# Softmax probabilities transposed on TensorE as 32-bit words, each holding two bf16 values

### Which function is being tuned?

```python
xn = _layernorm(x, axis=-1)
q, k, v = (xn @ W).reshape(b, s, 16, 128)        # for Wq, Wk, Wv
scores = jnp.einsum('bqhd,bkhd->bhqk', q, k)
diff = pos[:, None] - pos[None, :]
mask = (diff < 0) | (diff >= 2048)
scores = jnp.where(mask[None, None], -jnp.inf, scores)
attn = jax.nn.softmax(scores / np.sqrt(128), axis=-1)
ctx = jnp.einsum('bhqk,bkhd->bqhd', attn, v).reshape(b, s, 2048)
s = ctx @ Wo
g = _silu(_L0_ffn_ref(xn, L0_ffn_W_g, L0_ffn_W_u, L0_ffn_W_d))
x = x + s * g
```

### What was edited?

ScalarE now writes key c and key c + 1152 of a query next to each other, so that 128 x 128 words of 32 bits hold two blocks of keys; the row is padded from 2176 to 2304 keys, with a fill of PSUM once at the start so that the padding's exponential is zero. TensorE transposes nine blocks of such words, seen as f32, against an f32 identity, in parts of 4, 4 and 1. The copies out of PSUM read every second bf16 value and write the two halves as two contiguous blocks. The values' matmuls address the blocks in the new order; their number and shape are unchanged.

```diff
--- before.py
+++ after.py
@@ -24,6 +24,8 @@
 FC = 64
 NQT = 128
 KEYS = 2176
+PAIRS = 9
+PW = 2 * 128 * PAIRS
 NCORES = 8
 SCALE = 1.0 / float(np.sqrt(np.float32(128.0)))
 LN_EPS = 1e-5
@@ -51,10 +53,10 @@
 def kh_col(s):       return ATT + s * 3072
 def qh_col(s):       return ATT + 6144 + s * 1024
 def vh_col(s):       return ATT + 8192 + s * 3072
-def p_col(s):        return ATT + 14336 + s * KEYS
-def pt_col(s):       return ATT + 18688 + s * KEYS
-def ev_col(s):       return ATT + 27392 + s * 2048
-def cx_col(s):       return ATT + 31488 + s * 512
+def p_col(s):        return ATT + 14336 + s * PW
+def pt_col(s):       return ATT + 18944 + s * PW
+def ev_col(s):       return ATT + 28160 + s * 2048
+def cx_col(s):       return ATT + 32256 + s * 512
 
 CBC = xn_col(12)
 def h_col(hc):       return CBC + 2048 + hc * 1024 if hc < NRES else (CBC if hc < 32 else ATT - 2048) + (hc - NRES) * 1024
@@ -125,7 +127,12 @@
 LASTC = 14
 
 
-PARTS = [(0, 8), (8, 16), (16, 17)]
+PARTS = [(0, 4), (4, 8), (8, 9)]
+
+
+def pt_at(r):
+
+    return 256 * (r % PAIRS) + 128 * (r // PAIRS)
 
 
 def beside_projections():
@@ -233,6 +240,7 @@
     wd = nc.dram_tensor("wd", [FC, 128, 2048], F32, kind="ExternalInput").ap()
     masks_in = nc.dram_tensor("masks", [128, 4224], BF16, kind="ExternalInput").ap()
     ident_in = nc.dram_tensor("ident", [128, 128], BF16, kind="ExternalInput").ap()
+    identf_in = nc.dram_tensor("identf", [128, 128], F32, kind="ExternalInput").ap()
     out_hbm = nc.dram_tensor("out", [T, D], F32, kind="ExternalOutput").ap()
 
     d_xq = nc.dram_tensor("d_xq", [8, 128, 2048], BF16, kind="Internal").ap()
@@ -249,10 +257,11 @@
             return stk.enter_context(nc.sbuf_tensor(name, shape, dt))
         def sem(name):
             return stk.enter_context(nc.semaphore(name))
-        AR = sb("AR", [128, 98304], BF16)
+        AR = sb("AR", [128, 98816], BF16)
         MASK = sb("MASK", [128, 4224], BF16)
         SIL = sb("SIL", [128, 2 * 512], F32)
         IDN = sb("IDN", [128, 128], BF16)
+        IDF = sb("IDF", [128, 128], F32)
         bn6 = sb("bn6", [128, 3 * 24], F32)
         bn2 = sb("bn2", [128, 3 * 2], F32)
         cols = sb("cols", [128, 3 * 10], F32)
@@ -262,9 +271,15 @@
         PAV = stk.enter_context(nc.psum_tensor("pav", [128, 512], F32))
         PA = [stk.enter_context(nc.psum_tensor(f"pa{i}", [128, 512], F32)) for i in range(2)]
         BANK = [SC[:, i * 512:(i + 1) * 512] for i in range(5)] + [PAV[:], PA[0][:], PA[1][:]]
-        PT = PAV[:].bitcast(BF16)
         XQT = SIL[:].bitcast(BF16)
         EDGE = MASK[:, 3072:4224].rearrange("p (t n) -> p t n", n=128)
+
+        def halves(n):
+
+            return PAV[:, 0:n * 128].bitcast(BF16).rearrange("p (i q e) -> p i e q", i=n, e=2)
+
+        def apart(v):
+            return v.rearrange("p (i e q) -> p i e q", e=2, q=128)
 
         def f32(c0, n):
             return AR[:, c0:c0 + 2 * n].bitcast(F32)
@@ -292,6 +307,7 @@
         s_mask = sem("s_mask")
         s_w = {WA: sem("s_wa"), WB: sem("s_wb"), WX: sem("s_wx")}
         s_id = sem("s_id")
+        s_idf = sem("s_idf")
         s_xqs = sem("s_xqs")
         s_xqt = sem("s_xqt")
         s_evst = [sem(f"s_evst{i}") for i in range(2)]
@@ -330,6 +346,7 @@
 
         s_s = sem("s_s")
         s_mx = sem("s_mx")
+        s_fill = sem("s_fill")
         s_exp = sem("s_exp")
         s_nrm = sem("s_nrm")
         s_t = sem("s_t")
@@ -414,7 +431,7 @@
                         if b < 4:
                             e.wait_ge(s_ev0, UNIT0 - 3 + b)
                         else:
-                            e.wait_ge(s_tne, 2 * CT)
+                            e.wait_ge(s_fill, 1)
                     mm = e.matmul(SC[:, b * 512:b * 512 + n], AR[:, q0:q0 + 128], AR[:, c0:c0 + n],
                                   start=True, stop=True)
                 mm.then_inc(s_s, 1)
@@ -451,26 +468,38 @@
                     e.wait_ge(s_pt, 3 * j + part)
 
             def transpose_p(j, part):
+
                 r0, r1 = PARTS[part]
                 if part == 0:
                     e.wait_ge(s_nrm, j + 1)
+                if j == 0 and part == 0:
+                    e.wait_ge(s_idf, 16)
                 bank_free(j, part)
-                transpose_block(PT, p_col(j % 2) + r0 * 128, r1 - r0).then_inc(s_t, 1)
+                words = f32(p_col(j % 2), 128 * PAIRS)
+                for i in range(r0, r1):
+                    tr = e.transpose(PAV[:, (i - r0) * 128:(i - r0 + 1) * 128],
+                                     words[:, i * 128:(i + 1) * 128], IDF[:])
+                tr.then_inc(s_t, 1)
 
             def values(p):
                 h, t0 = p // 4, 2 * (p % 4)
                 e.wait_ge(s_pt, 3 * (2 * p + 2))
                 if p % 4 == 0:
                     e.wait_ge(s_vl[h % 2], 16 * (h // 2 + 1))
-                pt = AR[:, pt_col(2 * (p % 2)):pt_col(2 * (p % 2)) + 2 * KEYS].rearrange("p (r n) -> p r n", n=128)
+
+                c0 = pt_col(2 * (p % 2))
                 for r in range(1, 17):
                     v0 = vh_col(h % 2) + (t0 + r) * 128
-                    e.matmul(PAV[:, 0:256], AR[:, v0:v0 + 128], pt[:, r:r + 17:16, :],
-                             start=(r == 1), stop=False)
+                    span = PW + pt_at(r - 1) - pt_at(r)
+                    first = c0 + pt_at(r)
+                    both = AR[:, first:first + 2 * span].rearrange("p (t n) -> p t n", t=2)[:, :, 0:128]
+                    e.matmul(PAV[:, 0:256], AR[:, v0:v0 + 128], both, start=(r == 1), stop=False)
                 v0 = vh_col(h % 2) + t0 * 128
-                e.matmul(PAV[:, 0:128], AR[:, v0:v0 + 128], pt[:, 0, :], start=False, stop=False)
+                e.matmul(PAV[:, 0:128], AR[:, v0:v0 + 128], AR[:, c0:c0 + 128], start=False, stop=False)
                 v0 += 17 * 128
-                e.matmul(PAV[:, 128:256], AR[:, v0:v0 + 128], pt[:, 33, :], start=False, stop=True).then_inc(s_av, 1)
+                c0 += PW + pt_at(16)
+                e.matmul(PAV[:, 128:256], AR[:, v0:v0 + 128], AR[:, c0:c0 + 128],
+                         start=False, stop=True).then_inc(s_av, 1)
 
             def gate(n, k0, k1):
                 hc, qb = divmod(n, 2)
@@ -732,7 +761,7 @@
                 e.wait_ge(s_exp, j + 1)
                 chain(e.reciprocal(smx[:, c0 + 3:c0 + 4], smx[:, c0 + 2:c0 + 3]))
                 e.wait_ge(s_st, own)
-                e.tensor_scalar(AR[:, p0:p0 + KEYS], AR[:, p0:p0 + KEYS], smx[:, c0 + 3:c0 + 4], None,
+                e.tensor_scalar(AR[:, p0:p0 + PW], AR[:, p0:p0 + PW], smx[:, c0 + 3:c0 + 4], None,
                                 ALU.mult).then_inc(s_nrm, 1)
 
             def maximum(j):
@@ -754,7 +783,7 @@
                 if part == 0 and j >= 4:
                     e.wait_ge(s_av, j // 2 - 1)
                 e.wait_ge(s_t, 3 * j + part + 1)
-                e.tensor_copy(AR[:, c0 + r0 * 128:c0 + r1 * 128], PT[:, 0:(r1 - r0) * 128]).then_inc(s_pt, 1)
+                e.tensor_copy(apart(AR[:, c0 + r0 * 256:c0 + r1 * 256]), halves(r1 - r0)).then_inc(s_pt, 1)
 
             def context(p):
                 c0 = cx_col(p // 2 % 2) + (p % 2) * 256
@@ -764,6 +793,8 @@
                 e.tensor_copy(AR[:, c0:c0 + 256], PAV[:, 0:256]).then_inc(s_cx, 1)
 
             e.wait_ge(s_mask, 16)
+            e.wait_ge(s_tne, 2 * CT)
+            e.memset(SC[:, KEYS:PW], -MASKED).then_inc(s_fill, 1)
             for step in beside_projections():
                 if step[0] == "mm" and step[3] == DC:
                     evict(step[1])
@@ -1033,7 +1064,9 @@
                 e.wait_ge(s_mx, j + 1)
                 if j >= 2:
                     e.wait_ge(s_t, 3 * (j - 1))
-                e.activation(AR[:, p0:p0 + KEYS], SC[:, 0:KEYS], AF.Exp, bias=smx[:, c0 + 1:c0 + 2], scale=-1.0,
+                e.activation(AR[:, p0:p0 + PW].rearrange("p (c e) -> p c e", e=2),
+                             SC[:, 0:PW].rearrange("p (e c) -> p c e", e=2), AF.Exp,
+                             bias=smx[:, c0 + 1:c0 + 2], scale=-1.0,
                              accum_out=smx[:, c0 + 2:c0 + 3]).then_inc(s_exp, 1)
 
             def evict_part(j, part):
@@ -1042,7 +1075,7 @@
                 if part == 0 and j >= 4:
                     e.wait_ge(s_av, j // 2 - 1)
                 e.wait_ge(s_t, 3 * j + part + 1)
-                e.copy(AR[:, c0 + r0 * 128:c0 + r1 * 128], PT[:, 0:(r1 - r0) * 128]).then_inc(s_pt, 1)
+                e.copy(apart(AR[:, c0 + r0 * 256:c0 + r1 * 256]), halves(r1 - r0)).then_inc(s_pt, 1)
 
             def sign(n):
 
@@ -1144,6 +1177,7 @@
                             ).then_inc(s_evst[b % 2], 16)
 
             e.dma_start(out=IDN[:], in_=ident_in).then_inc(s_id, 16)
+            e.dma_start(out=IDF[:], in_=identf_in).then_inc(s_idf, 16)
             b = 0
             for i in range(CT):
                 while b < UNIT0 // 4 and ORDER0.index(4 * b + 3) < evicted_after(i):
@@ -1475,7 +1509,7 @@
         in_maps.append({
```

(2 more changed lines are left out.)

### What does the profiler show before the change?

How to read it: one execution, slowest core, us unless ns; L and a number is a source line. 1 busy time by engine, 2 the same in 40 slices (tenths; PEclk the granted TensorE clock), 3 DMA queues, 4 the chain that set the end, 5 groups by cost and what they waited for, 6 DMA issues and landing times.

```text
span 2628.2 us, 39250 instructions; the slowest of 8 cores (2604.4 to 2628.2 us)
## 1 busy us (share of the span) xinstructions
PE 2571.2 (98%) x14368; PEld 1297.5 (49%) x14368; DVE 1284.4 (49%) x2114; ACT 1201.1 (46%) x1127; POOL 374.7 (14%) x454
## 2 busy tenths in 40 slices
PE   6988999999999999999999999999999999999999
PEld 3544455555555555555555544444444444444444
DVE  3463255555555555566666432676676661101011
ACT  5665234444444444557677501445454543333231
POOL 0000000000000000000000000445545551000000
PEclk9997889999999999999999999999999999999999
DMA  8732713304242414533333467655665668876581
GB/s 221 206 124 75 176 47 85 89 29 109 66 112 45 107 57 97 133 114 61 81 81 60 98 135 148 116 93 97 116 110 104 113 110 194 189 156 129 119 171 48
DMA packets 114811, 290.46 MB, mean 111 GB/s; under 512 B 10944, under 2 KB 52416, under 8 KB 110144
## 3 DMA queue, kind: packets, MB, share of 16 engines
q0 software_dynamic: 38432, 163.60, 34.4%
q1 hardware_dynamic: 72736, 99.18, 12.9%
q10 hardware_dynamic: 3456, 25.17, 2.9%
HBM read 358.68 MB, written 63.44 MB: 161 GB/s over the span
## 4 chain that ended last, share of the span: by engine, by line
PE 95%; DMA 2%; DVE 1%; ACT 1%; issue 1%; ACTq 0%; DVEq 0%
PE pa L395 13%; PE sc L552 13%; PE sc L619 11%; PE pa L391 9%; PE pa L489 5%; PE pav L425 5%; PE pa L506 5%; PE pa L552 5%; PE sc L418 4%; PE pav L468 4%; PE pa L619 4%; PE sc L395 3%; PE sc L391 3%; PE sc L528 3%; PE pav L552 2%; PE pav L619 2%
## 5 line engine op out<-in xcount | busy, mean ns | idle before, releaser
L1052 ACT ACTIVATE AR<-AR 128x2048 f16<-128x2048 bf16 (+1 forms) x192 | 360.0, 1907 | 295.4 <-DMA AR<-wd 202.8
L1045 ACT COPY AR<-pav 128x1024 bf16<-128x1024 bf16 x190 | 192.3, 1012 | 451.7 <-PE pav L425 451.7
L395 PE MATMUL pa<-AR 128*128 128x512 bf16 x1536 | 375.7, 386 | 0.0
L744 DVE CUSTOM_DVE_ANT_0 sc<-sc,MASK 128x1920 f32<-128x1920 f32 x128 | 277.1, 2165 | 138.8 <-PE sc L418 137.0
L552 PE MATMUL sc<-AR 128*128 128x512 f16 x1552 | 341.3, 379 | 0.0
L619 PE MATMUL sc<-AR 128*128 128x512 bf16 x1280 | 286.5, 379 | 0.0
L391 PE MATMUL pa<-AR 128*128 128x512 bf16 x1152 | 274.5, 379 | 0.0
L1036 ACT ACTIVATE AR<-sc,smx 128x2176 bf16<-128x2176 f32 x128 | 266.1, 2079 | 4.4 <-DVE smx L747 4.0
L552 PEld LDWEIGHTS sc<-AR 128*128 128x128 f16 x1552 | 151.8, 98 | 183.2
L926 DVE TENSOR_TENSOR AR<-AR,SIL 128x512 f32<-128x512 f32 x32 | 22.0, 687 | 396.3 <-ACT SIL L1125 396.3
L395 PEld LDWEIGHTS pa<-AR 128*128 128x128 bf16 x1536 | 142.1, 99 | 141.9 <-issue 23.7
(11 more groups left out here) (121 smaller groups left out, 2937.8 us busy)
## 6 DMA issues: line engine op xcount, KB each, us to landing
AR<-wg POOLq DMA_DIRECT2D x64, 512.0 KB, 5.8
AR<-wu POOLq DMA_DIRECT2D x64, 512.0 KB, 7.8
AR<-wd POOLq DMA_DIRECT2D x64, 512.0 KB, 7.6
AR<-x_tm ACTq DMA_DIRECT2D x16, 1024.0 KB, 7.3
d_v<-AR SPq DMA_DIRECT2D x24, 512.0 KB, 3.2
d_k<-AR SPq DMA_DIRECT2D x24, 512.0 KB, 4.8
AR<-d_k POOLq DMA_DIRECT2D x16, 768.0 KB, 6.9
AR<-d_v POOLq DMA_DIRECT2D x16, 768.0 KB, 8.9
```

The lines of the kernel that those rows point to most:

```text
L395: mm = e.matmul(bank, AR[:, w0:w0 + 128], tokens(0, b if kind == "k" else 4 + b, k), start=(k == 0), stop=(k == DC - 1))
L744: chain(e.tensor_tensor_reduce(SC[:, 128:2048], SC[:, 128:2048], MASK[:, 128 * t + 128:128 * t + 2048], -SCALE, 3e38, ALU.add, ALU.min, sm ...
L1052: e.sign(out, AR[:, w0:w0 + 2048]).then_inc(s_sign, 1)
```

### How fast was the old version?

| | |
|---|---|
| time, median of 3 runs | 2612.45 us (2612.09 to 2819.18) |
| span of the profiled execution, slowest core (core 1) | 2628.2 us; its own time beside the span is not among the figures |
| spans of the 8 cores in it | 2604.4 to 2628.2 us |
| mean granted TensorE clock, cores 0 and 1 / cores 2 to 7 | 0.984 / 0.994 to 0.995 |
| PE busy | 2571.2 us (98%), 14368 matmuls |
| DVE busy | 1284.4 us (49%) |
| ACT busy | 1201.1 us (46%) |
| chain that ended last | PE 95%, DMA 2%, DVE 1%, ACT 1%, issue 1% |
| stretch 700 to 1000 us (tiles beside projections) | PE 300.00, DVE 176.25, ACT 139.15 us busy, clock 1.00 |
| stretch 1250 to 1490 us (tiles beside gate and up) | PE 237.29, DVE 155.06, ACT 168.41 us busy, clock 1.00 |

### What was expected?

The prediction took TensorE to bound the kernel beside the projections and nearly so beside gate and up. It summed 2612 + 6 (transposes) + 16 (VectorE's copies) = about 2634 us, then put the likeliest at 2625 us, range 2575 to 2790.

### Did it help?

New time over old: 1.008, so slower.

The changed kernel takes 2633.06 us (median of four runs) against 2612.45 us before: ratio 1.008, 95% interval 1.0063 to 1.0097, so it is slower by about 20 us. One run of the changed kernel (3054.46 us) and two of the kernel before (2819.18 and 3038.39 us) fell in a slower state of the chip and are left out of the ratio; the three others of the changed kernel took 2631.73 to 2634.35 us.

A forecast was written before the change was run, and what follows sets the result against it.

The forecast's parts named there:

- The transposes win nothing: TensorE: nine 32-bit transposes likeliest at 110 ns each, 0.99 us, or +0.05 us a tile, +6 us in all.
- weights that are no longer hidden behind the previous matmul: TensorE: the wider weights' load shows between transposes, so each 32-bit one takes about two 55 ns passes, 110 ns.
- The strided copies beside gate and up: VectorE's copy of 1024 values, read one by one, takes about 1.2 us, 0.5 us more: 32 tiles, +16 us.
- Beside the projections the copies and the exponential cost nothing: ScalarE: copies unchanged at about one value a nanosecond; exponential 2.08 to about 2.20 us, within about 0.5 us of slack.
- The last step of the sum: Whole kernel: from the summed 2634 us down to a likeliest 2625 us.
- a somewhat better pitch: TensorE: 32-bit transposes following each other somewhat faster than the 110 ns assumed, so a time below 2634 us.
- The slower side: TensorE: four passes a 32-bit transpose, +133 us, about 2760 us with the copies; slower by over 2% given 0.40.
- The interleaved read: ScalarE's exponential slowed by its interleaved read would eat its 0.5 us of slack and add to the slower side.

### Why the time rose by 20 us, and where the prediction was right and wrong

The main cause of the 0.8% is VectorE's copy out of PSUM. It reads every second 16-bit value after the change, takes 1.23 us instead of 0.69 for 1024 values, and TensorE stands still 0.61 us in each of 33 tiles beside gate and up before it may overwrite the bank. With the copies of the changed kernel made contiguous and nothing else altered, the gate and up stretch fell from 394.6 to 376.5 us; with only VectorE's large copies of the old kernel made to read every second value, it rose from 377.7 to 395.4 us. That is 17.7 to 18.1 us of the 20. And nothing is won against it: there are half as many transposes, but each takes twice as long.

**The transposes win nothing: right, with the wrong reason for it.** The prediction took 110 ns for a 32-bit transpose against 55 ns for a bf16 one, and so +0.05 us a tile and +6 us in all. The trace shows 108 to 110 ns, and the stretch beside the projections, with 95 tiles, grew by 2.9 us, 0.03 us a tile. So this term was sized at twice what it cost or more (with contiguous copies both stretches together were 1.7 us longer than before); 8 bf16 transposes take 0.44 us and 4 f32 ones 0.43, and only the part of one pair of blocks grew, from 0.06 to 0.11 us. The prediction laid the doubled pitch to weights that are no longer hidden behind the previous matmul. That step is false: extra f32 transposes with half the weight columns kept 0.11 us although their loads were shorter (111 ns instead of 140), while extra ones with 96 streamed columns and 96 rows instead of 128 took 0.08 us although their loads were as long as ever (142 ns). So the pitch doesn't follow the load. It fits streaming, at about twice the time for each 32-bit column; that the number of rows has no part in it was not shown.

**The strided copies beside gate and up: right.** Forecast were 1.2 us for the copy, 0.5 us more waiting in each of 32 tiles and +16 us; measured were 1.23 us, a start of part 2 that comes 0.53 us later, in 33 tiles, and +16.9 us over the stretch. The price came from the trace before, where VectorE reads 512 four-byte values out of PSUM in 0.68 us. One value at a time costs about the same whether it has two bytes or four: 256 strided bf16 values take 0.41 to 0.43 us, and so do the 256 four-byte values that it reads out of the same bank. The Trainium skill, page "VectorE: DVE Perf Modes", section "What auto-detection actually checks", says that the mode which packs two 16-bit values into a read needs every tensor at a step of plus or minus one; its section "Why PSUM operands drop a tier" says that this is the best mode an operand in PSUM can have. By that rule a step of two takes the packing away and halves the rate, and the trace agrees: from 128 to 1024 contiguous values the copy grows from 0.22 to 0.69 us, 0.52 ns a value, and from 256 to 1024 strided ones from 0.43 to 1.23 us, 1.04 ns a value.

**Beside the projections the copies and the exponential cost nothing: right.** There ScalarE makes the large copies; they take 1012 ns with and without the stride, and the stretch took the same 849.2 us with strided and with contiguous copies. The longer exponential, 2186 ns instead of 2079, stayed inside its slack: in the tile read it ended 0.64 us ahead of the next scores. No run took the padding away alone; the 0.03 us that the transposes of a tile grew by, times 95, already gives the 2.9 us.

**The last step of the sum: wrong.** The terms gave 2612 + 6 + 16 = 2634 us, and the prediction then lowered its figure to 2625 us for "a somewhat better pitch". Nothing in the trace before spoke for a better pitch, and the measured one is 108 to 110 ns, the 110 ns of the sum. The measured time is 2633 us. The shading cut the forecast slowdown from 22 us to about 13, from 0.8% to 0.5%, where about 20 us, 0.8%, were measured. That the unshaded sum lies within 1 us is partly luck: its transposes were 3 to 4 us too dear and its copies 1 to 2 us too cheap.

**The slower side** that it named, four passes a transpose and about 2760 us, didn't occur: the trace shows two times the bf16 pitch, not four. The interleaved read didn't slow the exponential either: 2304 values in 2186 ns are 0.95 ns a value, and 2176 in 2079 ns were 0.96.

### What carries over to other kernels?

Ask what a transposition costs for each byte, not how many instructions it takes: here 32-bit words halved the number of transposes and doubled the pitch of each, so TensorE won nothing. Before an access pattern is moved into a copy out of PSUM, ask which engine makes that copy and who waits for the bank: the same stride was free on ScalarE (1012 ns either way), and cost 0.54 us on VectorE just where TensorE had only four matmuls to do until it needed the bank. And when the terms read from a trace add up to a figure, leave it alone unless something in the trace speaks for moving it.

### What did the runs show that was not expected?

An f32 transpose over 64 rows between ones over 128 rows is not overlapped with its neighbours: the pitch went from 110 ns to 200 to 260 ns, and with 1152 of them added the changed kernel took 3028 us instead of 2633. With 96 rows the loads stayed hidden, at 80 to 110 ns. Why 64 rows behave otherwise was not tried further.

The gate and up stretch of the changed kernel with contiguous copies was 1.2 us shorter than before (376.5 against 377.7 us). In the kernel before, TensorE waited 0.9 us in that stretch for VectorE's copy, in two places, and in the changed kernel with contiguous copies not at all (the same on cores 2, 3, 4, 5 and 7); that covers most of it. Why these two waits went was not isolated.
